# Scatters that add tile results in memory, in place of stored results that VectorE adds

### What is the reference?

```python
def _L0_ffn_ref(hidden_states, gate_weight, ...):
    topk_weight, topk_idx = _route(hidden, gate_weight, e_score_correction_bias)   # 4 of 16 experts for a token
    topk_weight = topk_weight / (topk_weight.sum(-1, keepdims=True) + 1e-20) * ROUTED_SCALE
    weight_matrix = (one_hot * topk_weight[..., None]).sum(1)
    g = jnp.einsum('th,nfh->ntf', hidden, gate_w)
    u = jnp.einsum('th,nfh->ntf', hidden, up_w)
    act = jax.nn.silu(g) * u
    routed = jnp.einsum('ntf,nhf,tn->th', act, down_w, weight_matrix)
    return routed + _swiglu(hidden, sh_gate_w, sh_up_w, sh_down_w)
...
h = _layernorm(x, axis=-1) * (1 + ca) + sa
x = x + ga * _L0_attn_ref(h, ...)
h = _layernorm(x, axis=-1) * (1 + cb) + sb
x = x + gb * _L0_ffn_ref(h, ...)
```

### What was edited?

The array of results is gone. Even tiles scatter onto the rows of `out` itself, odd tiles onto a second array `sums_by_token`, and the scatter adds to what is there. SyncE clears `sums_by_token` during the attention stage, 128 KB in each of 16 turns. ScalarE's queue stores the rows of `x_all` to `out` ahead of the tiles: chunks 0 to 2 with the shared expert's result in them, chunk 3 without it. Two scatters in flight must not add to the same row, so a scatter waits until the one two tiles back, which went to the same array, has landed. At the end GpSimd issues four DMAs of 512 KB that add `sums_by_token` to `out`, memory to memory, and one that adds the shared expert's result for chunk 3 from SBUF. VectorE's three additions for each token tile fall away. A listed row carries one token number in place of 16 places, so it has 273 elements, not 288, and two routing steps of VectorE are left out.

```diff
@@ -43,7 +43,7 @@
 TPC = CH // P
 NCA = 3
 
-ZW = D + 2 * NE
+ZW = D + NE + 1
 CAP = S + P
 ZROWS = NE * CAP + P
 FT = TOPK * S // P + NE
@@ -123,7 +123,7 @@
 
 def build(nc, x, wqkv, wo, rms_w, gate_weight, bias, wbig, c, wmod, cf, cb, out):
     z_dram = nc.dram_tensor("tokens_by_expert", (ZROWS, ZW), F32, kind="Internal").ap()
-    y_dram = nc.dram_tensor("results_by_token", (S * TOPK, D), F32, kind="Internal").ap()
+    y_sums = [out, nc.dram_tensor("sums_by_token", (S, D), F32, kind="Internal").ap()]
     with ExitStack() as ctx:
         def sb(name, shape, dt=F32):
             return ctx.enter_context(nc.sbuf_tensor(name, shape, dt))
@@ -287,10 +287,9 @@
         s_fw = sem("tile_weights_taken")
         s_fx = sem("tile_places_taken")
         s_fys = [sem(f"tile_stored{i}") for i in range(4)]
-        s_yl = [sem(f"results_loaded{i}") for i in range(4)]
-        s_c1 = sem("results_halved")
-        s_c2 = sem("results_summed")
-        s_c3 = sem("tokens_done")
+        s_yz = sem("sums_cleared")
+        s_oi = sem("rows_without_experts_stored")
+        s_os = sem("odd_sums_added")
         s_g = sem("gate_product")
         s_u = sem("up_product")
         s_sl = sem("silu_ready")
...
@@ -425,6 +423,12 @@
                     for g_ in range(NKV):
                         row = SLOT * g_ + HD
                         sp.dma_start(qt[row:row + 1, n % 3, :, :], mt[NKV * g_:NKV * (g_ + 1), :]).then_inc(s_md, 16)
+                if j >= 2:
+                    if j == 2:
+                        sp.wait_ge(s_ones, ONES)
+                    t = j - 2
+                    if t < NT:
+                        sp.dma_start(y_sums[1][P * t:P * (t + 1), :], zpad[:, 0:D]).then_inc(s_yz, 16)
                 if j < 6:
                     for i in range(3 * j, min(3 * j + 3, NT)):
                         sp.dma_start(w_f[:, i * WCH:(i + 1) * WCH], wbig[i, :, :]).then_inc(s_wl, 16)
@@ -457,18 +461,7 @@
                     sp.dma_start(xt[:, i, :], z_dram[bass.ds(rows[0][i], P), :]).then_inc(s_zl[i], 16)
 
             ftiles(sp, tile_loads)
-
-            for i in range(4):
-                sp.wait_ge(s_fys[i], 16 * FT // 4)
-            for t in range(4):
-                sp.dma_start(yc[:, t, :], y_dram[TOPK * P * t:TOPK * P * (t + 1), :].rearrange("(p k) d -> p (k d)", k=TOPK)).then_inc(s_yl[t], 16)
-            for t in range(NT):
-                sp.wait_ge(s_c3, t + 1)
-                sp.dma_start(out[P * t:P * (t + 1), :], x_all[:, t, :]).then_inc(s_out, 16)
-                if t + 4 < NT:
-                    n = t + 4
-                    sp.dma_start(yc[:, t % 4, :], y_dram[TOPK * P * n:TOPK * P * (n + 1), :].rearrange("(p k) d -> p (k d)", k=TOPK)).then_inc(s_yl[t % 4], 16)
-            sp.wait_ge(s_out, 16 * NT)
+            sp.wait_ge(s_out, 16 * NC)
 
 
         @block.gpsimd
@@ -587,18 +580,32 @@
                         pool.wait_ge(s_fyr, t.times(1, 1 - UN))
                         pool.wait_ge(s_fys[i % 4], turn(t, 4, 16, -16))
                     g.tensor_copy(wsel[:, i:i + 1], xt[:, i, bass.ds(e + D, 1)]).then_inc(s_fw, 1)
-                    g.tensor_copy(isel[:, i:i + 1], xt[:, i, bass.ds(e + (D + NE), 1)]).then_inc(s_fx, 1)
+                    g.tensor_copy(isel[:, i:i + 1], xt[:, i, D + NE:ZW]).then_inc(s_fx, 1)
                 if flive(j, 4):
                     u = t + (-4)
                     i = u.d % UN
                     pool.wait_ge(s_fyr, u.times(1, 1))
                     pool.wait_ge(s_fx, u.times(1, 1))
-                    g.indirect_dma_start(out=y_dram, out_offset=bass.IndirectOffsetOnAxis(ap=isel[:, i:i + 1], axis=0),
-                                         in_=fy[:, i % 4, :], in_offset=None, bounds_check=S * TOPK - 1,
-                                         oob_is_err=False).then_inc(s_fys[i % 4], 16)
+                    if j >= 6:
+                        pool.wait_ge(s_fys[(i - 2) % 4], turn(u + (-2), 4, 16, 16))
+                    elif i % 2:
+                        pool.wait_ge(s_yz, 16 * NT)
+                    else:
+                        pool.wait_ge(s_oi, 16 * NT)
+                    g.indirect_dma_start(out=y_sums[i % 2], out_offset=bass.IndirectOffsetOnAxis(ap=isel[:, i:i + 1], axis=0),
+                                         in_=fy[:, i % 4, :], in_offset=None, bounds_check=S - 1, oob_is_err=False,
+                                         compute_op=ALU.add).then_inc(s_fys[i % 4], 16)
 
             for j in range(FT + 4):
                 places(Tile(0, j), j)
+            for i in range(4):
+                pool.wait_ge(s_fys[i], 16 * FT // 4)
+            for ci in reversed(range(NC)):
+                at = slice(CH * ci, CH * (ci + 1))
+                g.dma_start(out[at, :], y_sums[1][at, :], accum_op=ALU.add, max_dma_last_dim=8192).then_inc(s_out if ci < NCA else s_os, 16)
+            pool.wait_ge(s_os, 16)
+            pool.wait_ge(s_fin, 2 * NC)
+            g.dma_start(out[CH * NCA:S, :].rearrange("(t p) d -> p t d", p=P), x_all[:, TPC * NCA:NT, :], accum_op=ALU.add, max_dma_last_dim=8192).then_inc(s_out, 16)
 
 
         @block.vector
@@ -628,6 +635,7 @@
 
             dve.wait_ge(s_const, 48)
             v.tensor_copy(cb_s[:], cb_stage).then_inc(s_ones, 1)
+            v.tensor_copy(zrow[:, :, D + NE], cf_s[:, C_TOK:C_TOK + NT]).then_inc(s_ones, 1)
 
             dve.wait_ge(s_su_act, 1)
             chain(v.tensor_scalar(silu_c[:, 2, :], silu_c[:, 1, :], 1.0, None, ALU.add))
...
@@ -759,15 +767,10 @@
                 link(v.tensor_scalar(sm, sm, 1e-20, 1.0 / ROUTED_SCALE, ALU.add, ALU.mult))
                 link(v.reciprocal(gtmp[:, rb:2 * rb], sm))
                 link(v.tensor_tensor(zrow[:, n:n + rb, D:D + NE], E3(wgt), bc(gtmp[:, rb:2 * rb], 2, NE), ALU.mult))
-                dve.wait_ge(s_msk, b + 1)
-                link(v.tensor_tensor_scan(place, cf_s[:, C_SEG:C_SEG + rb * NE], msk[:, n:n + rb, :].rearrange("p t e -> p (t e)"),
-                                          0.0, ALU.mult, ALU.add))
-                link(v.tensor_tensor(zrow[:, n:n + rb, D + NE:ZW], E3(place), bc(cf_s[:, C_TOK + n:C_TOK + n + rb], 2, NE), ALU.add))
-
             def route_places(b):
 
                 n, rb = BATCHES[b]
-                sc, ch, mk, rep, wgt, tmp, place = buffers(rb)
+                sc, ch, mk, rep, wgt, tmp = buffers(rb)
                 dve.wait_ge(s_rk, b + 1)
                 v.tensor_tensor(E3(tmp), E3(rank_place(b, banks)), bc(cf_s[:, C_BASE:C_BASE + NE], 1, rb), ALU.add).then_inc(s_rkr, 1)
                 dve.wait_ge(s_rkr, b + 1)
@@ -975,27 +978,14 @@
 
             ftiles(dve, halves)
 
-            def add_routed(t):
-                y_ = yc[:, t % 4, :]
-                dve.wait_ge(s_yl[t % 4], 16 * (t // 4) + 16)
-                v.tensor_tensor(y_[:, 0:2 * D], y_[:, 0:2 * D], y_[:, 2 * D:4 * D], ALU.add).then_inc(s_c1, 1)
-                dve.wait_ge(s_c1, t + 1)
-                v.tensor_tensor(y_[:, 0:D], y_[:, 0:D], y_[:, D:2 * D], ALU.add).then_inc(s_c2, 1)
-                dve.wait_ge(s_c2, t + 1)
-                v.tensor_tensor(x_all[:, t, :], x_all[:, t, :], y_[:, 0:D], ALU.add).then_inc(s_c3, 1)
-
             for nn in (6, 7):
                 act_(nn)
                 low(nn)
-                add_routed(2 * (nn - 6))
-                add_routed(2 * (nn - 6) + 1)
-            for t in range(4, TPC * NCA):
-                add_routed(t)
-            add_shared(3, 0)
-            add_shared(3, 1)
-            dve.wait_ge(s_fin, 2 * NC)
-            for t in range(TPC * NCA, NT):
-                add_routed(t)
+            dve.wait_ge(s_oi, 16 * NT)
+            for pr in range(2):
+                dve.wait_ge(s_ytr, NCA * 2 + pr + 1)
+                n = TPC * NCA + 2 * pr
+                v.tensor_copy(x_all[:, n:n + 2, :], banks[BK_YT][:].rearrange("p (t d) -> p t d", t=2)).then_inc(s_fin, 1)
 
 
         @block.scalar
@@ -1142,6 +1132,14 @@
                     high(0)
                     silu(1)
 
+            def rows_store(ci):
+
+                act.wait_ge(s_x1, NT)
+                if ci < NCA:
+                    act.wait_ge(s_fin, 2 * ci + 2)
+                for t in range(TPC * ci, TPC * (ci + 1)):
+                    a.dma_start(out[P * t:P * (t + 1), :], x_all[:, t, :]).then_inc(s_oi, 16)
+
             turns(act, body)
             route_exp(NT - 1)
 
@@ -1151,11 +1149,15 @@
             high(2)
             high(3)
             ffn_rows(1)
+            rows_store(NCA)
             silu(4)
             high(4)
             silu(5)
+            rows_store(0)
             high(5)
             ffn_rows(2)
+            rows_store(1)
+            rows_store(2)
 
             def tiles(t, j):
                 if flive(j, 0):
@@ -1570,7 +1572,7 @@
     cf[:, C_BASE:C_BASE + NE] = np.arange(NE) * CAP + 1
     cf[:, C_SEG:C_SEG + RBM * NE] = np.tile(np.arange(NE) > 0, RBM)
     p = np.arange(P)
-    cf[:, C_TOK:C_TOK + NT] = (np.arange(NT)[None, :] * P + p[:, None]) * TOPK - 1
```

(8 more changed lines are left out.)

### What does the profiler show before the change?

How to read it: one execution, slowest core, us unless ns; L and a number is a source line. 1 busy time by engine, 2 the same in 40 slices (tenths; PEclk the granted TensorE clock), 3 DMA queues, 4 the chain that set the end, 5 groups by cost and what they waited for, 6 DMA issues and landing times.

```text
span 452.8 us, 10414 instructions
## 1 busy us (share of the span) xinstructions
PE 364.6 (81%) x2750; PEld 268.1 (59%) x2751; DVE 264.7 (58%) x878; ACT 227.5 (50%) x580; POOL 237.0 (52%) x420
## 2 busy tenths in 40 slices
PE   1689889898898998979887669999989989998400
PEld 1567556565566665545665457787777877786200
DVE  3245865669976989752566424454445444453886
ACT  1222577776667766544641336565556655561100
POOL 1011225465357765877777416776767576864000
PEclk9998999999999999965978969999999999999655
DMA  8833410000012211222225744444454444501995
GB/s 248 322 133 136 137 59 22 25 21 20 20 33 87 73 61 48 87 82 77 78 104 179 247 124 138 149 149 139 128 162 150 137 146 155 160 23 39 329 358 201
DMA packets 35239, 56.44 MB, mean 125 GB/s; under 512 B 6969, under 2 KB 26240, under 8 KB 35200
## 3 DMA queue, kind: packets, MB, share of 16 engines
q1 hardware_dynamic: 28288, 38.13, 26.6%
q0 software_dynamic: 6912, 17.84, 10.9%
HBM read 32.36 MB, written 24.53 MB: 126 GB/s over the span
## 4 chain that ended last, share of the span: by engine, by line
PE 62%; DVE 14%; issue 8%; ACT 7%; DMA 4%; POOL 3%; SPq 1%; POOLq 0%; DVEq 0%; ACTq 0%
PE bank L1526 16%; PE bank L1542 8%; PE bank L1516 4%; PE bank L1253 4%; PE bank L1293 4%; PE bank L1424 4%; ACT scratch L1117 3%; PE bank L1278 3%; DMA w_f<-results_by_token 2%; PE bank L1387 2%; PE bank L1535 2%; PE bank L1301 2%; DVE mx L692 2%; DVE w_f L981 2%; ACT ot L1135 2%
## 5 line engine op out<-in xcount | busy, mean ns | idle before, releaser
L596 POOL DMA_INDIRECT results_by_token<-scratch,isel x80 | 78.5, 981 | 50.4 <-DVE scratch L973 28.3
L1167 ACT ACTIVATE qt<-bank,mod_cols 128x128 f32<-128x128 f32 x160 | 64.5, 454 | 53.6 <-PE bank L1516 52.9
L1526 PE MATMUL bank<-w_f,qt 128*128 x320 | 84.8, 388 | 1.3 <-ACT qt L1167 0.7
L567 POOL DMA_INDIRECT tokens_by_expert<-zrow,idx x64 | 63.5, 993 | 18.2 <-issue 16.6
L959 DVE TENSOR_TENSOR qt<-qt,bank 128x128 f32<-128x128 f32 x80 | 23.0, 288 | 79.0 <-ACT qt L1175 79.0
L1526 PEld LDWEIGHTS bank<-w_f,qt 128*128 128x128 f32 x320 | 55.5, 194 | 7.7 <-issue 2.5
L535 POOL TENSOR_TENSOR qk_s<-scratch 128x320 f32<-128x320 f32 x16 | 14.3, 897 | 64.4 <-DVE scratch L875 58.6
L1542 PE MATMUL bank<-w_f,qt 128*128 x160 | 47.9, 382 | 0.0
L692 DVE TENSOR_REDUCE mx<-bank 128x4 f32<-128x512 f32 x64 | 39.7, 683 | 9.7 <-PE bank L1253 9.3
L1516 PE MATMUL bank<-cf_s,xt 128*128 128x128 f32 x160 | 31.6, 281 | 11.7 <-issue 11.7
L973 DVE TENSOR_SCALAR scratch<-bank,wsel 128x256 f32<-128x256 f32 x80 | 38.0, 474 | 0.4 <-PE bank L1542 0.3
(11 more groups left out here) (194 smaller groups left out, 739.2 us busy)
## 6 DMA issues: line engine op xcount, KB each, us to landing
xt<-tokens_by_expert SPq DMA_DIRECT2D x80, 144.0 KB, 2.1
w_f<-results_by_token SPq DMA_DIRECT2D x16, 512.0 KB, 5.2
w_f<-in_wbig SPq DMA_DIRECT2D x16, 432.0 KB, 5.2
tokens_by_expert<-zpad SPq DMA_DIRECT2D x17, 144.0 KB
x_all<-in_x SPq DMA_DIRECT2D x16, 128.0 KB, 3.3
out<-x_all SPq DMA_DIRECT2D x16, 128.0 KB, 3.4
results_by_token<-scratch,isel POOLq DMA_INDIRECT x80
scratch<-in_wmod SPq DMA_DIRECT2D x2, 512.0 KB, 6.6
```

What stands on the lines that cost most here:

```text
L567: g.indirect_dma_start(out=z_dram, out_offset=bass.IndirectOffsetOnAxis(ap=idx[:, n, k:k + 1], axis=0), in_=zrow[:, n, :], in_offset=None) ...
L596: g.indirect_dma_start(out=y_dram, out_offset=bass.IndirectOffsetOnAxis(ap=isel[:, i:i + 1], axis=0), in_=fy[:, i % 4, :], in_offset=None, ...
L1167: a.activation(ht[:, i, k, :], banks[BK_FT + i][:, P * k:P * (k + 1)], ACT.Identity, bias=mod_cols[:, k:k + 1], scale=mod_cols[:, 2 + k:3 ...
L1526: last = mm(banks[BK_FG + i][:, 0:2 * F], ht[:, i, k, :], w_f[:, bass.ds(offs[0][t.d % UN] + (2 * GU + 2 * F * k), 2 * F)], start=(k == 0) ...
```

### How fast was the old version?

| | us |
|---|---|
| median of 3 runs (451.94 to 456.32) | 455.38 |
| the profiled execution, its own time | 454.61 |
| its span in the profile | 452.8 |
| busy: TensorE / VectorE / ScalarE / GpSimd | 364.6 / 264.7 / 227.5 / 237.0 |

### Did it help?

Run time went up by 7.0%.

| | before, us | after, us |
|---|---|---|
| median (4 runs each) | 455.04 | 486.79 (485.70 to 488.17) |
| ratio, 95% interval | | 1.070 (1.065 to 1.075) |
| profiled execution / its span | 454.61 / 452.8 | 485.70 / 483.8 |

What follows compares the result with a forecast made beforehand. The prediction took TensorE to set the loop, GpSimd close behind, and DMA transfers to fill the stage after it. Measured time 455.4 less 17 plus 2 gave 440 us, range 428 to 474 us.

Steps and rivals of the forecast that it cites:

- the price of a landing: Expert-tile loop: an adding scatter lands in 2.2 us plus up to a microsecond, so the loop costs 0 to 3 us.
- the 3.6 us of two tiles that would be free: Expert-tile loop: a scatter waits for the one two tiles back; landing within 2 x 1.79 = 3.6 us costs nothing.
- The hold: Expert-tile loop: time a scatter occupies GpSimd, 980 ns for the plain one; 1.5 us only in the slower case.
- 0.16 us a tile to spare: Expert-tile loop: GpSimd's spare time, 1.79 us a tile less 1.63 us between scatters that seemed to wait for nothing.
- The counter-case: Expert-tile loop: landing of 4.6 us or hold of 1.5 us, tile 2.3 us, 40 us more, 478 us; slower 0.28.
- the stage after the loop: After the loop: 2.5 MB added at 162 GB/s in 16 us, some 3 us besides; end 16 to 17 us earlier.
- halving the rate: After the loop: bytes read twice and written once cut 324 GB/s to 162 GB/s, so 2.5 MB take 16 us.
- TensorE's last chunk being done before the end: After the loop: TensorE finishes its last chunk before the predicted end near 436 us.
- the early stores cost nothing: Before the tiles: clearing 2 MB and the 16 stores fall where transfers have room.

### Why was the prediction wrong?

**The main cause.** The scatter that adds holds GpSimd longer and lands later than the one that stores, and the time went into the loop over 80 expert tiles: +42.8 us between the first and the last scatter (141.2 to 184.0), of +31.0 us in all. About half is the wait: a scatter may start only when the one two tiles back, to the same array, has landed. With four arrays in place of two, where that wait goes four tiles back, the loop took 161.8 us, 22 us less. The other half is GpSimd itself: an adding scatter holds it for 1.57 us where a plain one took 0.98, and with its two copies it needs 2.05 us a tile where TensorE needs 1.79. In the kernel before, with only the scatter made an adding one and none waiting for another, the loop took 161.2 us, 20 us more. With plain scatters and everything else of the change kept, which leaves most of the sums out of the output, the loop was back at 141.7 us and the kernel took 440.2 us. The two costs do not add as one would add waits: each sets a period, 2.05 us a tile for the hold, and 4.7 us for the landing of a pair of scatters, one to each array, which is 2.33 us a tile. The longer of them rules.

**The step that failed: the price of a landing.** The prediction took 2.2 us from the plain scatter plus up to one for the adding, held it against the 3.6 us of two tiles that would be free, and wrote 0 to 3 us for the loop. The chain of waits shows 3.7 to 3.9 us from start to landing in the loop, and about 0.85 us more until GpSimd starts the next scatter. That sum, 4.6 to 4.8 us, is the period of a pair. The landing was under-sized by about 0.6 us, and the way from the landing to the next start was left out; each of the two alone would have broken the 3.6 us (3.8 us, or 3.2 + 0.85). A way of this kind was readable before: in the kernel before, VectorE's scaling ended at 410.70 us (410.23 + 0.47) and the scatter behind it, GpSimd then idle, began at 411.48, 0.78 us later.

```profile
319.62 0.47 DVE L973 TENSOR_SCALAR scratch<-bank,wsel 128x256 f32<-128x256 f32 x1
...
410.23 0.47 DVE L973 TENSOR_SCALAR scratch<-bank,wsel 128x256 f32<-128x256 f32 x1
411.48 0.98 POOL L596 DMA_INDIRECT results_by_token<-scratch,isel  x1 [1.31 <-DVE scratch L973]
```

**The hold was not priced in the likeliest case.** The prediction noted that GpSimd had 0.16 us a tile to spare, but gave the adding scatter the plain one's 980 ns. It took 590 ns more, and that alone cost 20 us, as the run with adding scatters that wait for no other shows. The 0.16 us was itself a misreading. It came from scatters 1.63 us apart (319.24 and 320.87) that seemed to wait for nothing, yet VectorE's scaling ended at 320.09 (319.62 + 0.47, shown above) and the scatter began 0.78 us later, as at 411.48 and in most tiles: VectorE set their pace. Where VectorE had finished 1.9 us ahead or more, the plain scatters came 1.46 us apart (362.67, 364.14, 365.59, 367.05). So about 0.33 us were spare, and GpSimd's own period grew from 1.46 to 2.05 us by the full 590 ns.

**The counter-case was the right one.** The prediction named, as the strongest way to slower, a landing of 4.6 us or a hold of 1.5 us, 2.3 us a tile, and 478 us in all, and gave slower 0.28. The loop took 2.33 us a tile. Its 4.6 us is what the landing (3.7 to 3.9) and the way to the next start measured together, not the landing alone. It coupled the two with an "or": the hold of 1.57 us by itself gives 2.05 us a tile, so only the landing wait brings 2.33. Nothing in the rows priced an adding scatter, and a margin of 0.4 us in 3.6 (3.2 against 3.6) was too thin for a guess to lean on.

**What came out near: the stage after the loop.** The forecast took 16 to 17 us off it, by halving the rate for data that is read twice and written once (2.5 MB in 16 us, 3 us for issue and landing). Measured: 15.4 us less from the last scatter to the end, and 20.1 us from the first final addition to the end, against 19. The run with plain scatters shows this gain alone: 23.1 us instead of 38.8 from the last scatter to the end, and a kernel 2.8% faster than before. So the gain was there, and the loop took it back nearly three times over. The rate was near too: with the DMA engines fully busy (467 to 478 us) the additions moved 171 to 210 GB/s, against 162 assumed. That the sum fits so well is in part luck. All additions had landed 16.3 us after the first was issued, 19 being allowed; then 3.8 us passed to the end of the span, nearly all of them until GpSimd had ended its program, and the forecast had no term for that. It also counted on TensorE's last chunk being done before the end. It was, but the last addition cannot start without it and waited for it until 473.4 us, while the one that has to land ahead of it had landed at 469.1. What that cost was not tried; the DMA engines had the other additions to move meanwhile.

**What stays open: the way to the loop.** The prediction let the early stores cost nothing. In the profiled execution the first scatter came 3.6 us later; the chain of waits shows the padding rows of the token lists landing late, while ScalarE's queue stores the output rows beside them.

```profile
253.00 11.05 DMA tokens_by_expert<-zpad
264.81 2.17 DMA xt<-tokens_by_expert
```

In two other kernels with the same stores the shift was 1.4 us (plain scatters) and 0.3 us (four arrays). The kernel before with only its scatter made an adding one has none of these stores, and its first scatter still came 1.0 us later (273.8). So these stores may delay the loop, but by how much was not settled, and no run took them alone away.

**What the wait is for, and what a landing was said to cost.** The Trainium skill, page "DMA: Bandwidth & Descriptors", section "Rules for kernel authors", says that an accumulating DMA reads its destination and writes it later, that nothing holds the bytes in between, and that one has to wait for the earlier DMA's semaphore. By that rule the wait can be put further back, with more arrays, but not dropped. No run here tried two additions to one array without a wait. The Trainium skill, same page, section "Anatomy of one DMA — SWDGE (gpsimd) path", gives about 2.0 us as the fixed cost of a DMA from GpSimd, with the time for its bytes on top. The trace has 2.2 us from the start of the last plain scatter to the first use of its rows, close to it, and 3.7 to 3.9 us for the adding one, so that figure does not carry over to it.

### What carries over to other kernels?

A scatter that adds is another instruction than a scatter that stores: price it apart, by how long it holds GpSimd and by how long it takes from its start to the start of whatever waits for it. When additions to one array have to wait for each other, work out both periods, the engine's own for each tile and the landing plus wake-up divided by the number of arrays, and hold the longer against the loop's bound. Where an engine seems to wait for nothing, compare its starts with the ends of what the program makes it wait for: a distance that stays the same, here 0.78 us, shows the wait that the profile did not name. A gain at the end of a kernel that is paid for in every turn of its longest loop has to be weighed turn by turn: here 0.54 us a tile, 80 times, against 15 us once.

### What did the runs show of the hardware?

- An adding scatter of 128 rows of 1 KB held GpSimd for 1.57 us, a plain one of the same rows 0.98, and GpSimd's queue moved 144 packets for it, not 48, with the same bytes (nearly all in packets of 1,024 bytes, not 4,096).
- Small GpSimd copies of 128 x 1 elements right behind an adding scatter show about 0.75 us each where they took 0.2 behind a plain one: they are recorded from 0.98 us after the scatter's start and end 0.2 to 0.3 us after its end. GpSimd's period with the two copies is 1.46 us for a plain scatter and 2.05 for an adding one.
- From start to landing the adding scatter took 3.7 to 3.9 us in the middle of the loop, beside the loads of the tiles; in the same chain of waits, near the loop's end, two of 2.73 us stand. Whether the loads make the difference was not tried. For plain scatters in the changed kernel the median was 2.5 us.
- GpSimd started an indirect DMA 0.78 us after the end of the VectorE instruction that it had waited for (kernel before), and about 0.85 us after the landing that it had waited for (changed kernel). Where it waited for nothing, 0.16 us lay between its last copy and the scatter, 0.30 us between two scatters.
- In the changed kernel GpSimd ended its program 3.5 us after its last DMA had landed (480.1 to 483.6). With plain scatters the same 3.5 us stand there (435.2 to 438.7). In the kernel before, whose last DMA was issued by SyncE, the span ended 0.4 us after the last landing.
